# A recurrent memory attention: key scores and first layer from one product per batch, softplus at another place

### What does this kernel compute?

```python
k, v, q = (causal_dwconv(hidden @ W.T, cw, cb) for each of k, v, q)        # D = 64
alpha = (sigmoid(hidden @ aW.T + ab) * 0.1).mean(-1)
eta   = (sigmoid(hidden @ eW.T + eb) * 0.9 + 0.05).mean(-1)
theta = (softplus(hidden @ tW.T + tb) * LR).mean(-1)
for c0 in range(0, S, 128):                                                # 8 chunks, one after the other
    g = grad of sum((silu(k_t @ W1.T) @ W2.T - v_t)**2) at the chunk's first state, clipped
    S_t = eta_t * S_{t-1} - theta_t * g_t ;  W_t = (1 - alpha_t) * W_{t-1} + S_t
    h = silu(q_t @ W1_t.T) ;  out_t = h @ W2_t.T
out = rmsnorm(retrieved @ Wo.T) * norm_g * (hidden @ gW.T + gb)
```

### Which lines change?

Before, a step made the scores (128 columns per batch, in A) and the first layer (64 columns, in C) by two sets of eight products with the same weights, KV. Now the state's first layer is copied next to the queries (QW, 192 columns), one product per batch makes both, four batches in A and four in C, and ScalarE's sigmoid, P1 and hid are read in two halves. The state no longer keeps a second copy of W1. The key norms come after the first half of the gated output, the turned x goes to BB first and then to A. ScalarE's softplus (`thetas`) leaves its place before the key squares and the sigmoid; it is now done in the next step, behind the copy of the turned first layer and ahead of the second half of the output norms. AB takes over the buffer that held Q. The first step keeps separate products.

```diff
-    Q, QAB = given.lent[0:2]
+    QW, QAB = sb("QW", [P, B, CH + D]), given.lent[1]
+    Q = QW[:, :, 0:CH]
...
+    def key_products(half):
+        return half[:, :, 0:2 * (CH + D)].rearrange("p a (b n) -> p a b n", n=CH + D)
+
+    def in_fours(a, h):
+        return a[:, h * HALF:(h + 1) * HALF, :].rearrange("p (a b) n -> p a b n", b=2)
...
             def scores(c):
-                dve.wait_ge(qk_made, c + 1)
-                v.tensor_tensor(P1[:], wide(A), M[:], ALU.mult).then_inc(p1_ready, 1)
-
-            def hidden(c, first):
-                dve.wait_ge(sig_ready, c + 1)
...
-                v.tensor_tensor(hid[:], wide(C)[:, :, 0:D], sig_h[:], ALU.mult).then_inc(hid_ready, 1)
+                for h, src in enumerate((A, C)):
+                    dve.wait_ge(sig_ready, 2 * c + h + 1)
+                    last = v.tensor_tensor(in_fours(P1, h), key_products(src)[:, :, :, 0:CH], in_fours(M, h), ALU.mult)
+                last.then_inc(p1_ready, 1)
+
+            def hidden(c):
+                dve.wait_ge(hid_m_ready, c)
+                for h, src in enumerate((A, C)):
+                    last = v.tensor_tensor(in_fours(hid, h), key_products(src)[:, :, :, CH:], in_fours(sig_h, h), ALU.mult)
+                last.then_inc(hid_ready, 1)
...
                     scores(c + 1)
+                    hidden(c + 1)
+                gated_output(c, par, 0)
+                if not last:
                     key_norms(c + 1, 1 - par)
-                    hidden(c + 1, False)
-                gated_output(c, par, 0)
...
+            def hidden(c, h):
+                act.wait_ge(qk_made, 2 * c + h + 1)
+                if h == 0:
                     act.wait_ge(slope_ready, c)
-                s.activation(sig_h[:], wide(C)[:, :, 0:D], ACT.Sigmoid).then_inc(sig_ready, 1)
+                s.activation(in_fours(sig_h, h), key_products(C if h else A)[:, :, :, CH:], ACT.Sigmoid).then_inc(sig_ready, 1)
...
                 s.copy(KV[par][0:D, :, :], wide(C)[0:D, :, :]).then_inc(hid_turned_copied, 1)
                 if not first:
+                    thetas(c, par, False)
                     output_norms(c - 1, first, 1)
...
-                s.copy(state[1 - par][:, :, 0:D], new[:, :, 0:D])
-                s.copy(state[1 - par][:, :, D:3 * D], new).then_inc(state_copied, 1)
+                s.copy(QW[0:D, :, CH:], new[0:D, :, 0:D])
+                s.copy(state[1 - par][:], new).then_inc(state_copied, 1)
...
                 if not last:
-                    thetas(c + 1, 1 - par, False)
+                    hidden(c + 1, 0)
                     keys(c + 1, False, final)
-                    hidden(c + 1, False)
+                    hidden(c + 1, 1)
...
             def turn_x(c, first):
-                for h, dst in enumerate((A, BB)):
+                for h, dst in enumerate((A, BB) if first else (BB, A)):
                     pe.wait_ge(x_normed, B * c + HALF * (h + 1))
                     if not first:
-
-                        pe.wait_ge(p1_ready if h == 0 else knorm_ready, c)
+                        pe.wait_ge(hid_ready if h else k_squared, c)
...
+            def queries_hidden(c, par):
+                pe.wait_ge(q_conv, TAPS * c + TAPS)
+                pe.wait_ge(state_copied, 2 * c)
+                pe.wait_ge(gate_read, 4 * c + 4)
+                for h, dst in enumerate((A, C)):
+                    if h:
+                        pe.wait_ge(gram_copied, c + 1)
+                        pe.wait_ge(lg_read, c)
+                    for j in range(HALF):
+                        b = h * HALF + j
+                        last = mm(key_products(dst)[:, j // 2, j % 2, :], KV[par][0:D, b, :], QW[0:D, b, :],
+                                  start=True, stop=True)
+                    last.then_inc(qk_made, 1)
...
                 keys(c + 1, 1 - par)
-                queries(c + 1, 1 - par)
-                hidden(c + 1, 1 - par, False)
+                queries_hidden(c + 1, 1 - par)
```

More of the change, by code:

```diff
@@ L838, in __init__ @@
         self.x2T = x2T.rearrange("p (k n) -> p k n", k=KH)
-        self.state = start[:, 0:3 * D * B].rearrange("p (b n) -> p b n", b=B)
+        self.state = start[:, 0:2 * D * B].rearrange("p (b n) -> p b n", b=B)
         self.norm_g = start[:, 3 * D * B:3 * D * B + H]
@@ L850, in __init__ @@
             (self.mean[:], d["mean"]), (self.one_fold[:], d["fold"]),
-            (self.fold_low[:], d["fold_low"]), (self.state[0:D, :, 0:D], d["w1T"]),
-            (self.state[0:D, :, D:2 * D], d["w1T"]), (self.state[0:D, :, 2 * D:3 * D], d["w2T"]),
+            (self.fold_low[:], d["fold_low"]), (self.state[0:D, :, 0:D], d["w1T"]), (self.state[0:D, :, D:2 * D], d["w2T"]),
             (self.read_w[0:D, :, 0:D], d["w2T"]), (self.read_w[D:P, :, 0:D], d["minus_i"])]
@@ L910, in memory_attention @@
     lead, idents = sb("lead", [P, B, CH]), sb("idents", [P, B, CH])
-    Q, QAB = given.lent[0:2]
+    QW, QAB = sb("QW", [P, B, CH + D]), given.lent[1]
+    Q = QW[:, :, 0:CH]
     KV = given.lent[2:4]
-    P1, M, AB = sb("P1", [P, B, CH]), sb("M", [P, B, CH]), sb("AB", [P, B, CH])
+    P1, M, AB = sb("P1", [P, B, CH]), sb("M", [P, B, CH]), given.lent[0]
     spare = sb("spare", [P, 1])
@@ L918, in memory_attention @@
     THETA, KNORM = two("THETA", [P, B]), two("KNORM", [P, B])
-    state, read_w = [given.state, sb("state1", [P, B, 3 * D])], given.read_w
+    state, read_w = [given.state, sb("state1", [P, B, 2 * D])], given.read_w
     sig_h, hid, slope = sb("sig_h", [P, B, D]), sb("hid", [P, B, D]), sb("slope", [P, B, D])
@@ L1128, in first_stats, with split_turned @@
                 moments_of(0, range(HALF, B))
-            def split_turned(c):
-                for h, src in enumerate((A, BB)):
+            def split_turned(c, first=False):
+                for h, src in enumerate((A, BB) if first else (BB, A)):
                     dve.wait_ge(x_turned_copied, 2 * c + h + 1)
@@ L1238, in key_norms, with first_scores, first_hidden @@
                 v.tensor_reduce(KNORM[par][:], k_sq[:], AX.X, ALU.add).then_inc(knorm_ready, 1)
-            def scores(c):
-                dve.wait_ge(qk_made, c + 1)
-                v.tensor_tensor(P1[:], wide(A), M[:], ALU.mult).then_inc(p1_ready, 1)
-            def hidden(c, first):
-                dve.wait_ge(sig_ready, c + 1)
-                if not first:
-                    dve.wait_ge(hid_m_ready, c)
-                v.tensor_tensor(hid[:], wide(C)[:, :, 0:D], sig_h[:], ALU.mult).then_inc(hid_ready, 1)
+            def first_scores():
+                dve.wait_ge(qk_made, 2)
+                v.tensor_tensor(P1[:], wide(A), M[:], ALU.mult).then_inc(p1_ready, 1)
+            def first_hidden():
+                dve.wait_ge(sig_ready, 2)
+                v.tensor_tensor(hid[:], wide(C)[:, :, 0:D], sig_h[:], ALU.mult).then_inc(hid_ready, 1)
+            def scores(c):
+                for h, src in enumerate((A, C)):
[7 more added lines that the diff above has]
+                last.then_inc(hid_ready, 1)
             def slope_of(c):
@@ L1366, in _ @@
             first_stats()
-            split_turned(0)
+            split_turned(0, True)
             stats_of(1)
@@ L1379, in _ @@
             key_norms(0, 0)
-            scores(0)
-            hidden(0, True)
+            first_scores()
+            first_hidden()
             step(0, 0, True, False)
@@ L1440, in q_projection @@
                     act.wait_ge(qab_ready, c)
-                    act.wait_ge(qk_made, c)
+                    act.wait_ge(qk_made, 2 * c)
                 act.wait_ge(q_copied, c + 1)
@@ L1480, in keys, with first_hidden @@
                 s.activation(k_sq[:], wide(BB)[:, :, 0:D], ACT.Square).then_inc(k_squared, 1)
-            def hidden(c, first):
-                act.wait_ge(pre_made, c + 1)
-                if not first:
+            def first_hidden():
+                act.wait_ge(pre_made, 1)
+                s.activation(sig_h[:], wide(C)[:, :, 0:D], ACT.Sigmoid).then_inc(sig_ready, 2)
+            def hidden(c, h):
+                act.wait_ge(qk_made, 2 * c + h + 1)
+                if h == 0:
                     act.wait_ge(slope_ready, c)
-                s.activation(sig_h[:], wide(C)[:, :, 0:D], ACT.Sigmoid).then_inc(sig_ready, 1)
+                s.activation(in_fours(sig_h, h), key_products(C if h else A)[:, :, :, CH:], ACT.Sigmoid).then_inc(sig_ready, 1)
             def hidden_turned(c, par, first):
@@ L1682, in score @@
                     last = mm(wide(dst)[:, b, :], KV[par][0:D, b, :], Q[0:D, b, :], start=True, stop=True)
-                last.then_inc(qk_made, 1)
+                last.then_inc(qk_made, 2)
             def keys(c, par):
@@ L1693, in queries, with hidden @@
                 score(par, A)
[L1696 to L1701, removed]
+            def queries_hidden(c, par):
[11 more added lines that the diff above has]
+                    last.then_inc(qk_made, 1)
+            def hidden(par):
+                pe.wait_ge(gram_copied, 1)
```

(10 more changed lines are left out.)

### What did one profiled run look like?

How to read it: one execution, slowest core, us unless ns; L and a number is a source line. 1 busy time by engine, 2 the same in 40 slices (tenths; PEclk the granted TensorE clock), 3 DMA queues, 4 the chain that set the end, 5 groups by cost and what they waited for, 6 DMA issues and landing times. The chain is left out here.

```text
span 870.7 us, 15634 instructions
## 1 busy us (share of the span) xinstructions
PE 739.7 (85%) x5817; PEld 661.2 (76%) x5817; DVE 617.9 (71%) x1319; ACT 429.4 (49%) x906; POOL 255.5 (29%) x189
## 2 busy tenths in 40 slices
PE   5449899997668989989999999999868248999996
PEld 2139899997557878868888887888856038999996
DVE  0867677861385989879788987987763676777861
ACT  1505355550455566585666658665432415465550
POOL 0053612203212225061432506133232035603212
PEclk9758989999687999999898999999967659999999
DMA  9978524321401003031130402102020735624100
GB/s 345 394 269 260 203 97 133 103 61 37 139 0 49 2 22 125 2 97 50 48 96 0 145 0 82 63 0 97 0 85 13 242 109 175 198 94 139 60 19 31
DMA packets 57841, 88.91 MB, mean 102 GB/s; under 512 B 6592, under 2 KB 48704, under 8 KB 57664
## 3 DMA queue, kind: packets, MB, share of 16 engines
q1 hardware_dynamic: 45808, 70.18, 23.6%
q0 software_dynamic: 3840, 10.49, 3.6%
q10 hardware_dynamic: 8144, 7.61, 2.8%
HBM read 74.63 MB, written 22.02 MB: 111 GB/s over the span
## 5 line engine op out<-in xcount | busy, mean ns | idle before, releaser
L617 PE MATMUL ps<-weights_high_down,moe_hidden_high 128*128 128x256 f32 (+1 forms) x384 | 107.9, 281 | 0.0
L619 PE MATMUL ps<-weights_high_down,moe_hidden_low 128*128 128x256 f32 (+1 forms) x384 | 107.0, 279 | 0.0
L618 PE MATMUL ps<-weights_low_down,moe_hidden_high 128*128 128x256 f32 (+1 forms) x384 | 106.9, 278 | 0.0
L617 PE MATMUL ps<-moe_normedT_high,weights_high_up 128*128 128x320 f32 x256 | 86.5, 338 | 10.2 <-DVE moe_normedT_low L453 3.9
L481 DVE SCALAR_TENSOR_TENSOR moe_hidden_low<-ps,moe_hidden_high 128x320 fp32r<-128x320 f32 x128 | 62.6, 489 | 39.0 <-ACT moe_hidden_high L579 34.7
L579 ACT ACTIVATE moe_hidden_high<-ps 128x320 fp32r<-128x320 f32 x128 | 56.2, 439 | 62.8 <-PE ps L619 56.3
L618 PE MATMUL ps<-moe_normedT_low,weights_high_up 128*128 128x320 f32 x256 | 83.5, 326 | 0.0
L619 PE MATMUL ps<-moe_normedT_high,weights_low_up 128*128 128x320 f32 x256 | 83.4, 326 | 0.0
L1057 POOL TENSOR_TENSOR att_o_rs<-att_o_mean,minus_half 128x4 f32<-128x4 f32 x16 | 16.2, 1014 | 196.3 <-DVE att_o_mean L1301 196.3
L618 PEld LDWEIGHTS ps<-weights_low_down,moe_hidden_high 128*128 128x128 f32 (+1 forms) x384 | 68.7, 179 | 0.0
L619 PEld LDWEIGHTS ps<-weights_high_down,moe_hidden_low 128*128 128x128 f32 (+1 forms) x384 | 68.6, 179 | 0.0
(11 more groups left out here) (291 smaller groups left out, 2106.4 us busy)
## 6 DMA issues: line engine op xcount, KB each, us to landing
weights_raw_up<-in_w SPq DMA_DIRECT2D x16, 1024.0 KB
weights_raw_down<-in_w SPq DMA_DIRECT2D x16, 1024.0 KB
first_xt<-in_xT SPq DMA_DIRECT2D x8, 1024.0 KB, 7.2
weights_rows<-x SPq DMA_DIRECT2D x8, 1024.0 KB, 5.3
out_x<-weights_rows SPq DMA_DIRECT2D x8, 1024.0 KB, 4.4
weights_rows<-x ACTq DMA_DIRECT2D x7, 1024.0 KB, 5.5
weights_rows<-x SPq DMA_DIRECT2D x2, 512.0 KB, 4.3
weights_raw_up<-in_w_x SPq DMA_DIRECT2D x1, 704.0 KB
```

Source lines behind the costliest of these rows:

```text
L617: mm(dst, high_l, high_r, start=start, stop=False)
L618: mm(dst, high_l, low_r, start=False, stop=False)
L619: return mm(dst, low_l, high_r, start=False, stop=stop)
```

### What were the times without the change?

| | before |
|---|---|
| time, median of 3 runs | 877.48 us (875.84 to 878.4) |
| the profiled execution | 872.45 us, span 870.7 us |
| TensorE (PE) busy | 739.7 us, 85% |
| VectorE (DVE) busy | 617.9 us, 71% |
| ScalarE (ACT) busy | 429.4 us, 49% |
| GpSimd (POOL) busy | 255.5 us, 29% |
| mean granted TensorE clock | 0.9 of full speed |

### Did it help?

Change in run time: +2.3%.

The changed kernel is slower: 894.71 us, median of 10 runs (892.67 to 901.94), against 877.44 us before (10 runs beside them); the ratio is 1.0226 with a 95% interval of 1.0185 to 1.0268. The ratios, here and in the experiments, leave out executions more than 1.5% above the fastest of the same kernel: two of the 13 of the kernel before beside the experiments, and four of the ten of the kernel with the gap filled. The profiled execution took 899.28 us, span 897.5 us.

What follows compares the result with a forecast made beforehand. One chain through all engines was taken to bound the seven hand-overs. A net +1.1 to +1.7 us per step gave +8 to +12 us, with some clock +11, so 888.5 us, range 879 to 898.

Steps and rivals of the forecast that it cites:

- The hand-over gets shorter: At seven hand-overs between attention steps: hid done near 527.0 instead of 530.17, turned layer's copy 2.2 to 2.7 us sooner.
- Softplus takes it back: On ScalarE before the output norms: softplus delays them 1.7 to 2.3 us, net +1.1 to +1.7 us per step.
- The clock: TensorE's longer gap ahead of the turn of the result, some 3 us, may cost clock as well; no separate size.
- The count of steps: Seven attention steps, each losing the same net, give +8 to +12 us in all.
- The other side: Over all seven steps: norms' delay absorbed and the 2.4 us gain kept, about 861 us; faster given 0.14.

### Why was the prediction right in direction, and what it sized wrong?

The prediction was a slowdown to 888.5 us, between 879 and 898; measured were 894.71 us, against 877.44 before. The main cause of the measured outcome is the place of softplus: put behind the copy of the turned first layer and ahead of the second half of the output norms, it made TensorE wait about 4 us per step for the turn of the result, and run at a lower clock after that wait (0.83 to 0.88 of full speed over the next 90 products, 1.00 before). With softplus alone moved in the old kernel, and nothing else of the change, the time was 893.92 us; with the norms and softplus swapped in the changed kernel, and nothing else, it was 866.56 us, against 877.84 us before.

- **The hand-over gets shorter.** The forecast was hid done 3.2 us sooner and the copy of the turned layer 2.2 to 2.7 us sooner. Counted from the start of the KM product (VectorE's, keys times decay, ahead of hid in both kernels), hid ended after 3.51 us instead of 7.03, and the copy began after 5.67 us instead of 9.01, in the step shown: 3.5 and 3.3 us sooner, a little more than forecast.
- **Softplus takes it back.** The forecast was 4.44 us on ScalarE at the new place, the output norms later by 1.7 to 2.3 us, and a net 1.1 to 1.7 us per step once VectorE's slope was allowed for. Softplus took 4.42 us there (602.46 to 606.88), but with the larger gain ahead of it the norms began only 0.9 us later (10.99 us after KM instead of 10.08), and with 0.5 us absorbed at VectorE's slope the turn of the result started 0.4 us later (15.69 instead of 15.31). Over six steps it started 0.3 to 2.4 us later, 1.20 in the mean. With the gap filled by unread products, so that the clock stayed up, a step took 52.79 us in the mean against 51.56 us before: 1.23 us, the same delay. That this mean lies inside the forecast is partly luck. Four of the six steps lost 0.3 to 0.9 us; the two after a return of the loop lost 1.9 and 2.6 us, and in these TensorE stood still in the turn of x without a wait that the profile names.
- **The clock.** This is the term that was mis-sized. The prediction named the gap of some 3 us and that it "may cost clock as well", but put it in its sum with next to nothing (8 to 12 us from the delay, 11 in all). The gap was 4.1 us: in the step shown 0.39 were there before, 3.34 are the gain of the hand-over, in which TensorE now arrives sooner, and 0.38 the later start. So the gain itself made most of the gap. The stretch of 90 products behind it took 14.82 us in the mean at a granted clock of 0.83 to 0.88 instead of 12.88 us at 1.00: 1.94 us per step, more than the delay itself. The 1.20 us of the later start and these 1.94 make up the 3.14 us that a step lost. Fifteen unread products in the gap brought 1.91 us per step back (54.70 to 52.79), 11.5 over six steps. The Trainium skill, "TensorE: Matmul & The Clock Gate", section "HAM oscillation — how this bites in real kernels", describes a kernel in which each wait for a transfer of data lets the clock fall so that the next tile starts slow, every time; here the wait is for another engine's result, and the trace agrees, with the turn at 1.94 us after a wait of 4.11 us and at 1.09 us after one of 0.39 us.
- **The count of steps.** Seven equal losses were assumed. Six steps lost 3.14 us each in the mean, 18.8 us together. The first step has no softplus ahead of its norms, and it got shorter, from 49.33 to 48.29 us between its hid and the next. The last step lost again: its turn waited 6.05 us instead of 2.56. These sums come from one traced execution of each kernel, 5.0 us below its median before (872.45 us) and 4.6 above it after (899.28 us), so they show where the time went and do not add up to the 17.3 us between the medians.
- **The other side.** The strongest way to a gain was put at about 861 us, with the norms' delay absorbed. With norms and softplus swapped the time comes near that, 866.56 us, though not with the delay absorbed: the norms are no longer delayed, and softplus delays the gradient instead, 1.34 us per step. The gain of the hand-over was real, and the change spent it one call later.
- **The joint product.** The prediction gave the saved products on TensorE no term in its sum. While softplus stands where the change put it, none shows: the times of the whole change (ratio 1.0226, 1.0185 to 1.0268) and of softplus moved alone (1.0206, 1.0122 to 1.029) can't be told apart. Of the earlier hid, softplus made the most: counted from the read of the last gate columns, hid ended after 10.17 us before, 7.12 with softplus moved alone and 6.65 in the whole change. What the joint product would be worth with the norms ahead of softplus was not measured.

### What carries over to other kernels?

When work is moved off a critical hand-over, look at what stands behind its new place in the same engine's list. Here a block of 4.4 us went from ahead of one chain to ahead of another, and one swapped pair of calls made the difference between 2.3% slower and 1.4% faster. Price an idle stretch of TensorE twice, as the delay and as the lower clock of the products behind it; a few products that nobody reads in the gap tell the two apart.

### What did the runs show of the hardware?

I had not expected the clock's part to be larger than the wait's own delay. Behind a wait of 4.0 to 4.1 us the granted clock of the next 14.4 to 15.5 us averaged 0.81 (with softplus alone moved in the old kernel) to 0.88, and the eight transposes of the turn took 1.4 to 2.0 us instead of 1.1. With 3.56 us of unread products and 0.73 us of wait in the same place it stayed at 1.00.

With softplus alone moved, one of the six windows reads:

```profile
549.72:565.11 15.39, 15.39 (x90) 13.81 (x92) 14.49 (x35) 7.72 (x7) 7.94 (x5) 0.82 0.41 136
```

And in the three kernels with the new order of the turn of x (the whole change, and the two made from it), TensorE stood still in that turn after the loop's return, for reasons that the profile does not name. In the changed kernel:

```profile
543.73 1.72 PE L1638 MATMUL ps<-ident,weights_rows 128*128 128x128 f32 x14 [1.23 <-issue]
...
546.37 0.44 PE L1638 MATMUL ps<-ident,weights_rows 128*128 128x128 f32 x2 [0.92 <-issue]
```

The steps that begin with these stops, the third and the fifth of the six, are 0.7 to 1.5 us longer than the steps beside them (55.5 and 55.1 us against 54.0 to 54.8). The kernel before, and the one with softplus alone moved, show no such pair of steps. What causes it stays open.
